# Inverse norms on ScalarE, a new issue order, and cleared-tile matmuls in a fused transformer kernel

### Which function is being tuned?

```python
x = _layernorm(x + _L0_attn_ref(x, ...))       # x: 8 x 256 x 128
# _L0_ffn_ref, for each of 6 layers, on shift_tokens(x):
q, k, v = split(x @ Wqkv)                      # 16 heads of 64
q = q / maximum(norm(q), 1e-12) * q_scale      # k likewise
q, k = rotary(q), rotary(k)
out = softmax(mask(q @ k.T * 8)) @ v           # a block of 32 tokens sees 64 keys
x = out @ Wo + x
x = (a * gelu(gate)) @ W2 + b2 + x             # a, gate from layernorm(x) @ W1 + b1
# at the end
x = _layernorm(x + _L0_ffn_ref(x, ...))
```

### What was edited?

The inverse norms are made in another way: GpSimd clamps the sum of squares (`guard`), ScalarE takes logarithm, exponential and square (`guess_norm`), and VectorE does two steps in place of ten. The first attention is written out step by step in another order, with two banks for the projections in turn, and its weights and value bias are loaded in smaller parts in another order. A cleared tile is multiplied by itself at four places before the six layers. The transfers that lay out V are placed by beats, with the part that crosses from tile 0 to tile 1 apart. All beat tables are new, and `LAG` goes from 3076 to 2524.

```diff
-RSQRT_BITS = 0x5F3759DF
-CUBIC = 2
-NORM_OPS = 2 + 4 * CUBIC
-NORM_MULTIPLE = (8 / 3) ** CUBIC
+NORM_SCALE = 2.0 ** 16
+NORM_OPS = 2
+NORM_MULTIPLE = -2.0 / NORM_SCALE ** 0.5
+QKW_PARTS = (0, 2, 4, PAIRS)
+WARM_START, WARM_SUM, WARM_NORM, WARM_TURN = 9, 3, 9, 2
-LAG = 3076
+LAG = 2524
...
+GUARD = (1984, 2584), (1536, 4776)
+GUESS_NORM = (896, 2520), (928, 3312)
+NORM_STEPS = ((1096, 1680), (2104, 2328)), ((800, 976), (2536, 2768))
+LAY_OUT_V = 3528, 5880
+CROSS_V, NEXT_REST, NEXT_WQKV = 4576, 3112, 3824
...
+            load_qkw(0)
+            load_values(0)
+            load_qkw(1)
             sp.dma_start(lw, d["lw"]).then_inc(lw_in, 16)
+            load_qkw(2)
+            load_values(1)
...
+            def guard(l, t, h):
+                at = slice(HEADS * h, HEADS * h + HEADS)
+                pool.wait_ge(summed[t], 4 * l + 2 * h + 2)
+                nc.gpsimd.tensor_scalar(n2[t][:, at], n2[t][:, at], 1e-24, None, ALU.max).then_inc(guarded[t], 1)
...
+            def stay_busy(bank, times):
+                for _ in range(times):
+                    nc.tensor.matmul(bank[:, 0:PARTS], warm[:, :], warm[:, :], start=True, stop=True, skip_group_check=True)
...
+            pe.wait_ge(warm_cleared, 1)
+            stay_busy(psT[0], WARM_START)
             project1(0)
+            project1(1)
+            score_pair1(0)
             values1(0)
+            project1(2)
+            score_pair1(1)
...
+            stay_busy(psT[0], WARM_SUM)
-            for step in (deviations, turn_xn):
-                for t in range(TILES):
-                    step(0, t)
+            for t in range(TILES):
+                deviations(0, t)
+            stay_busy(psT[0], WARM_NORM)
+            for t in range(TILES):
+                turn_xn(0, t)
+            stay_busy(psT[0], WARM_TURN)
...
+            def guess_norm(l, t, h):
+                at = slice(HEADS * h, HEADS * h + HEADS)
+                use_table(EXP_SET)
+                act.wait_ge(guarded[t], 2 * l + h + 1)
+                nc.scalar.activation(log_n2[t][:, at], n2[t][:, at], ACT.Ln, scale=NORM_SCALE).then_inc(norm_logged[t], 1)
+                act.wait_ge(norm_logged[t], 2 * l + h + 1)
+                nc.scalar.activation(guess[t][:, at], log_n2[t][:, at], ACT.Exp, scale=-0.5).then_inc(norm_guessed[t], 1)
+                act.wait_ge(norm_guessed[t], 2 * l + h + 1)
+                nc.scalar.activation(guess2[t][:, at], guess[t][:, at], ACT.Square).then_inc(guess_squared[t], 1)
...
+            max_head1(0, 0)
             store_v1(0)
...
+                x, r, r2 = n2[t][:, at], guess[t][:, at], guess2[t][:, at]
                 if i == 0:
+                    dve.wait_ge(guess_squared[t], 2 * l + h + 1)
+                    op = nc.vector.scalar_tensor_tensor(out=r2, in0=r2, scalar=NORM_SCALE, in1=x, op0=ALU.mult, op1=ALU.mult)
                 else:
+                    dve.wait_ge(norm_ops[t], NORM_OPS * (2 * l + h) + 1)
+                    op = nc.vector.scalar_tensor_tensor(out=rn[t][:, at], in0=r2, scalar=-3.0, in1=r, op0=ALU.add, op1=ALU.mult)
                 op.then_inc(norm_ops[t], 1)
```

More of the change, by code:

```diff
@@ L79 @@
[L79 to L91, removed]
@@ L106 @@
-DEV_STEPS = (7208, 7232, 7408), (6792, 7208, 7264)
-LAST_DEV_STEPS = (3504, 3936, 4472), (1360, 3896, 4744)
+LAG = 2524
+PROJECT_QK = (0, 120, 1040, 1392), (288, 312, 640, 936)
+PROJECT_V = (1296, 1848), (584, 1504)
+TURN_QK = (2480, 3048, 3336, 3440), (1656, 2456, 3408, 4072)
+MASK = (2536, 3056), (1776, 4384)
+SCORE = (3400, 4144), (3312, 4592)
+SHIFT = (3456, 4184), (3632, 5016)
+TURN_P = (4160, 4888), (4528, 5048)
+PV = (4496, 5656), (4880, 5376)
+TURN_C = (5648, 6024), (5056, 5880)
+WO_AT = (6200, 6248), (6216, 6368)
@@ new lines @@
+CENTRE = 6680, 6664
+TURN_XN = 7296, 7136
+UP = (7408, 7520), (7800, 7808)
+DOWN = 7736, 7992
+SQUARE = (664, 688, 1392, 1648), (344, 360, 632, 1560)
+STORE_V = (1592, 2112), (840, 2152)
+STORE_QK = (2392, 3040, 3192, 3624), (2584, 3864, 4056, 4648)
+EXP = (3672, 5272), (4520, 5136)
+STORE_P = (4704, 5960), (4944, 5608)
+STORE_C = (6560, 6600), (5944, 6224)
+SQUARE_DEV = 7224, 6544
+GELU = 7952, 7144
+ROTATE = (176, 760, 1736, 2096), (0, 256, 1216, 3016)
+SUM_SQUARES = (344, 544, 1408, 1768), (1, 64, 304, 1664)
@@ new lines @@
+MAX = (2848, 3832), (3336, 4656)
+SUM_WEIGHTS = (3776, 4712), (3912, 5072)
+RECIP = (4000, 5248), (4896, 5376)
+NORM_CTX = (4352, 5840), (5128, 5544)
+RESID = 6304, 6120
+NORMAL = 7088, 6809
+GAIN = 7552, 6928
+HIDDEN = 7688, 7216
+OUT = 7864, 7536
+ADD = (1488, 2288, 2632, 3704), (1680, 3392, 5432, 6288)
+SCALE_QK = (2289, 2568, 3312, 3784), (2280, 4392, 5456, 6504)
+LAST_CENTRE = 944, 7992
+LAST_SQUARE_DEV = 7176, 5200
+LAST_NORMAL = 6960, 7736
+LAST_SUM = 224, 1064
+GUARD = (1984, 2584), (1536, 4776)
@@ L242, in both @@
             return [sb(f"{name}{t}", shape) for t in range(TILES)]
-        n2, rn, guess = both("n2", [PARTS, 2 * HEADS]), both("rn", [PARTS, 2 * HEADS]), both("guess", [PARTS, HEADS])
-        product = both("product", [PARTS, HEADS])
+        n2, log_n2, guess, guess2, rn = (both(name, [PARTS, 2 * HEADS]) for name in ("n2", "log_n2", "guess", "guess2", "rn"))
         nm, sums, rinv = both("nm", [PARTS, HEADS]), both("sums", [PARTS, HEADS]), both("rinv", [PARTS, HEADS])
@@ L253, in postln_kernel @@
         y, yo = xg, xn
-        x_in, params_in, consts_in, vb_in, scales_in = sem("x_in"), sem("params_in"), sem("consts_in"), sem("vb_in"), sem("scales_in")
-        qkw_in, vw_in, lw_in = [sem("qkw_in0"), sem("qkw_in1")], sem("vw_in"), sem("lw_in")
+        x_in, params_in, consts_in, scales_in = sem("x_in"), sem("params_in"), sem("consts_in"), sem("scales_in")
+        qkw_in, vw_in, vb_in, lw_in = [sem(f"qkw_in{i}") for i in range(len(QKW_PARTS) - 1)], sems("vw_in"), sems("vb_in"), sem("lw_in")
         wqkv_in, rest_in = sems("wqkv_in"), sems("rest_in")
@@ L260, in postln_kernel @@
         y_stored = sems("y_stored")
[L262 removed]
+        cleared, warm_cleared, halves_ready, tables_ready, qb8_ready, gains_ready = sem("cleared"), sem("warm_cleared"), sem("halves_ready"), sem("tables_ready"), sem("qb8_ready"), sem("gains_ready")
         proj1, v1_done, qk1_stored, v1_stored = sem("proj1"), sem("v1_done"), sem("qk1_stored"), sem("v1_stored")
@@ L274, in postln_kernel @@
         scored, maxed, shifted, exped, sums_done, pv_done, recip_done, ctx_ready = (sems(n) for n in ("scored", "maxed", "shifted", "exped", "sums_done", "pv_done", "recip_done", "ctx_ready"))
-        norm_ops = sems("norm_ops")
+        guarded, norm_logged, norm_guessed, guess_squared, norm_ops = (sems(n) for n in ("guarded", "norm_logged", "norm_guessed", "guess_squared", "norm_ops"))
         wo_done, ln_in, centred, csq_done, logged, guessed, dev_ops, xn_done, xn_turned, xg_done = (
@@ L328, in _, with cross_v @@
                 load_rest(l)
+            def cross_v(l):
+                sp.wait_ge(cleared, 1)
+                need(sp, pv_done[1], 2 * l)
+                sp.wait_ge(v_stored[0], 2 * l + 2)
+                for a in range(2):
+                    sp.dma_start(Vw[1][HEAD * a:HEAD * a + WINDOW, 0, a], V[0][PARTS - WINDOW:PARTS, a]).then_inc(v_in[1], 16)
             def lay_out_v(l, t):
                 sp.wait_ge(cleared, 1)
+                if t == 0:
+                    need(sp, pv_done[0], 2 * l)
                 sp.wait_ge(v_stored[t], 2 * l + 2)
-                need(sp, pv_done[t], 2 * l)
                 for a in range(2):
@@ L339, in lay_out_v, with beat @@
                     if t == 1:
-                        sp.wait_ge(v_stored[0], 2 * l + 2)
-                        sp.dma_start(Vw[1][at:at + WINDOW, 0, a], V[0][PARTS - WINDOW:PARTS, a]).then_inc(v_in[1], 16)
                         sp.dma_start(Vw[1][at + WINDOW:at + LOOK, 0, a], V[1][0:WINDOW, a]).then_inc(v_in[1], 16)
-            for l in range(LAYERS):
-                lay_out_v(l, 0)
-                if 1 <= l < LAYERS - 1:
-                    for t in range(TILES):
-                        sp.wait_ge(w2_done[t], l)
-                    load_rest(l + 1)
[L350 to L354, removed]
+            def beat(l, t, s):
+                if s == LAY_OUT_V[t]:
+                    lay_out_v(l, t)
+                if t == 1 and s == CROSS_V:
+                    cross_v(l)
+                if t == 1 and s == NEXT_REST and 1 <= l < LAYERS - 1:
+                    for k in range(TILES):
+                        sp.wait_ge(w2_done[k], l)
+                    load_rest(l + 1)
+                if t == 1 and s == NEXT_WQKV and l < LAYERS - 2:
+                    for k in range(TILES):
+                        sp.wait_ge(proj_done[k], 4 * l + 4)
+                        sp.wait_ge(projv_done[k], 2 * l + 2)
                     load_wqkv(l + 2)
+            over_beats(beat, lambda t, s: None)
             for t in range(TILES):
@@ L394, in _ @@
         def _(pe):
+            def stay_busy(bank, times):
+                for _ in range(times):
```

(215 more changed lines are left out.)

72 lines of the change are left out of this document (19 added, 53 removed).

### What did one profiled run look like?

One profiled execution on the slowest core, in us unless ns is written; L12 is line 12 of the kernel. 1 busy time (PEld: TensorE's weight loads), 2 busy tenths in 40 slices (PEclk: granted clock), 3 DMA queues, 4 the chain that ended last, 5 costly groups with the idle time before them and its releaser, 6 DMA issues.

```text
span 334.3 us, 7331 instructions; the slowest of 8 cores (328.6 to 334.3 us)
## 1 busy us (share of the span) xinstructions
PE 276.4 (83%) x2702; PEld 184.8 (55%) x2726; DVE 256.1 (77%) x730; ACT 204.6 (61%) x453; POOL 127.7 (38%) x113
## 2 busy tenths in 40 slices
PE   2798966688898988998898898988989898898662
PEld 1455532245665656656475655765547665476552
DVE  0277536589889898798987989879999799996624
ACT  2276842256684776847768487584885756866434
POOL 9353000555404565035650346523356324554000
PEclk9999995599999999999999999999999999998987
DMA  6999000030550333602427015271061300304000
GB/s 147 306 309 330 27 0 0 0 83 15 127 190 2 95 131 89 227 2 68 156 70 249 3 41 182 65 212 43 15 209 44 84 2 3 94 17 112 1 2 16
DMA packets 10691, 31.51 MB, mean 94 GB/s; under 512 B 2080, under 2 KB 2848, under 8 KB 9120
## 3 DMA queue, kind: packets, MB, share of 16 engines
q1 hardware_dynamic: 10656, 31.04, 31.1%
HBM read 19.89 MB, written 0.13 MB: 60 GB/s over the span
## 4 chain that ended last, share of the span: by engine, by line
PE 61%; ACT 14%; DVE 13%; issue 6%; DMA 3%; SPq 1%; DVEq 0%; ACTq 0%
PE psT L496 8%; PE psC L556 7%; PE psB L481 5%; PE psA L481 4%; PE psC L490 4%; PE psB L520 4%; PE psB L539 4%; DMA arena<-vb_dram 3%; PE psC L571 3%; PE psA L520 3%; PE psA L565 3%; PE psB L565 3%; ACT arena L698 2%; PE psC L496 2%; PE psC L462 2%
## 5 line engine op out<-in xcount | busy, mean ns | idle before, releaser
L377 POOL TENSOR_TENSOR arena<-arena 128x512 f32<-128x512 f32 x48 | 61.0, 1271 | 89.0 <-DVE arena L838 88.4
L382 POOL TENSOR_TENSOR arena<-arena,rn 128x512 f32<-128x512 f32 x48 | 49.8, 1042 | 78.4 <-DVE rn L865 77.0
L496 PE MATMUL psT<-ident,arena 128*128 128x128 f32 x288 | 43.0, 275 | 11.2 <-POOL arena L382 8.3
L496 PEld LDWEIGHTS psT<-ident,arena 128*128 128x128 f32 x288 | 33.3, 141 | 27.7 <-ACT arena L684 14.8
L844 DVE TENSOR_REDUCE n<-arena 128x8 f32<-128x512 f32 x48 | 32.0, 677 | 2.5 <-ACT arena L675 2.5
L618 ACT ACT_TABLE_LOAD x25 | 32.1, 1283 | 1.2 <-PEq L1004 0.7
L481 PE MATMUL psA<-wqkv,XS 128*128 128x512 f32 x48 | 28.0, 667 | 3.9 <-issue 2.1
L490 PE MATMUL psC<-wqkv,XS 128*128 128x512 f32 x48 | 26.3, 632 | 2.5 <-DVE arena L838 2.5
L692 ACT COPY kT<-psT 64x512 f32<-64x512 f32 x48 | 27.9, 581 | 0.1
L684 ACT COPY arena<-psT 128x512 f32<-128x512 f32 x24 | 14.1, 586 | 21.8 <-PE psT L496 21.1
L481 PE MATMUL psB<-wqkv,XS 128*128 128x512 f32 x48 | 26.9, 644 | 0.0
(11 more groups left out here) (108 smaller groups left out, 588.3 us busy)
## 6 DMA issues: line engine op xcount, KB each, us to landing
wqkv<-wqkv_dram SPq DMA_DIRECT2D x6, 1536.0 KB, 7.9
Vw<-arena SPq DMA_DIRECT2D x72, 128.0 KB, 2.4
rest<-rest_dram SPq DMA_DIRECT2D x6, 1045.0 KB, 5.4
Vw<-arena SPq DMA_DIRECT2D x24, 64.0 KB, 2.1
arena<-qkw_dram SPq DMA_DIRECT2D x1, 768.0 KB, 10.5
scales<-scales_dram SPq DMA_DIRECT2D x1, 768.0 KB, 12.5
arena<-vw_dram SPq DMA_DIRECT2D x1, 512.0 KB, 6.1
arena<-vb_dram SPq DMA_DIRECT2D x1, 512.0 KB, 11.4
```

What stands on the lines that cost most here:

```text
L377: nc.gpsimd.tensor_tensor(qs[t][j], qs[t][j], qc[t][j % 2], ALU.add).then_inc(added[t], 1)
L382: nc.gpsimd.tensor_tensor(heads(qs[t][j]), heads(qs[t][j]), rn[t][:, HALF_HEADS * j:HALF_HEADS * j + HALF_HEADS].unsqueeze(2) .to_broadcas ...
L496: mm = nc.tensor.transpose(bank[:, 128 * c:128 * c + 128], source[:, 128 * c:128 * c + 128], ident[:, :])
```

### What were the times without the change?

| | |
|---|---|
| median of 3 runs | 335.1 us (334.75 to 336.12) |
| profiled execution | 336.07 us, span of its slowest core 334.3 us |
| spans of the 8 cores | 328.6 to 334.3 us |
| TensorE matmul busy | 276.4 us (83%) |
| VectorE busy | 256.1 us (77%) |
| ScalarE busy | 204.6 us (61%), with 25 table loads of 1283 ns |
| GpSimd busy | 127.7 us (38%) |
| chain that ended last | TensorE 61%, ScalarE 14%, VectorE 13%, issue 6%, DMA 3% |

### What was predicted before the run?

It took the six layers as dominant, with VectorE near its limit and TensorE also seldom free. From 335.1 us it took 9 (layers), 3 (lag), 4 and 4 (first attention) and 2 (clock): about 313 us, range 303 to 325.

### Did it help?

Run time went down by 4.2%.

The changed kernel takes 320.7 us (median of 4 runs, 318.76 to 322.0) against 335.45 us before (4 runs, 334.75 to 336.12): a ratio of 0.958, with a 95% interval of 0.954 to 0.961. The profiled execution took 320.24 us, and its slowest core had a span of 318.5 us.

What follows compares the result with a forecast made beforehand.

Steps and rivals of the forecast that it cites:

- the clock's 2 us: Around the layer norm before the layers: cleared matmuls fill pauses after which the clock was at half; some 2 us back.
- A quarter to a third of VectorE's relief becomes time, 9 us in all: Six layers: 32 of 40 norm steps off VectorE, some 5.4 us per layer, giving 1.5 us per layer, 9 in all.
- The lag gives 3 us at the end: End of the kernel: the shorter lag ends tile 1 about 3 us sooner.
- The first attention wins 4 + 4 us: Before the layers: exponentials start some 4 us sooner; a new order wins 4 us where pairs wait for maxima.
- The cleared tile gives back 2 us, as VectorE bounds much of that stretch: After the layer norm: filled pauses avoid the half clock; only some 2 us, since VectorE bounds much there too.
- The way to a slower end: Norm chain over GpSimd, ScalarE and VectorE, each in fixed order, stalls behind other work; about 338 us; slower 0.04.
- The price of 338 us: If the norm chain stalls: 2 us more on each half-layer of scaled keys, less the gain before the layers.

### Why was the prediction right in its range, and wrong in its terms?

The forecast was 313 us with a range of 303 to 325; measured were 320.7 us, a gain of 14.75 us where 22 were forecast. The main cause of the gain is that each layer became shorter, 40.74 us in place of 42.87: between the slowest cores of the two traces, 12.0 of 15.8 us lie in the last five layers, 1.5 of them because one layer was longer on the slowest core before. It takes the new order and the lighter VectorE together. With eight of VectorE's ten norm steps left out and nothing else changed, the old kernel kept layers of 42.85 us and took 335.4 us. With small VectorE products added to the new order (in a kernel that also loads its projection weights in four parts), nothing waiting for them, a layer went from 40.73 to about 47.75 us and more, and the kernel from 313.8 to 363.0 us. Which part of the new order does it (the beats of the engines, the shorter lag, the transfers of V) was not taken apart. That the sum came into its range is partly luck: on the slowest core the layers gave 12.0 us where 9 were put down, the end 2.5 for 3, the start of the layers 0.1 for 8, and the first layer, for which only the clock's 2 us were put down, 1.2.

- **"A quarter to a third of VectorE's relief becomes time, 9 us in all" had the wrong rule.** VectorE was busy 37.8 of 42.9 us per layer, and that was read as a limit. It was not one: the chain of waits of the old order ran through TensorE (29.9 of 42.9 us), ScalarE's stores, an exponential and a table load of 1.2 us, and the relief lay beside it. In the new order no table load of a layer is in the chain, and 7.2 us more of VectorE's work made a layer 7.0 us longer. The relief itself was 4.1 us of busy time per layer and not the 5.4 us of the prediction (32 steps of 0.17 us). Leaving eight of ten steps out of the old kernel took off 4.75 us; in the new one a small step of the layer norm took 640 ns on average in place of 219, 0.8 us per layer. On core 0 five layers gave 10.1 us. The two kernels that put one norm method into the other's order took 420.7 and 369.0 us, so neither part has a value of its own to be added up. Whether an order laid out for the old norms could also beat 42.87 us was not tried.
- **The first layer was missing from the sum, but for the clock.** From its first matmul to tile 0's first feed-forward output it took 34.6 us in place of 40.9, so 6.3 us were won there, 2.1 of them the layer's general gain. The new order spaces the first layer's matmuls less: before the change TensorE was busy 1.55 us between 60 and 64 us, at half clock, and after it, even without the cleared tile, 3.83 us at full clock. Here too it takes the lighter VectorE: with the ten steps back in the new order this stretch took 44.1 to 46.7 us. The slowest core kept only 1.2 us of the 6.3, as TensorE paused there (below).
- **"The lag gives 3 us at the end" was near in its mechanism, and too large in its effect.** Tile 1 follows tile 0 by 13.2 us in place of 15.8, but the stretch after tile 0's last feed-forward output became only 1.4 us shorter on core 0, and 2.5 us between the slowest cores. No run changed the lag alone.
- **"The first attention wins 4 + 4 us" was mis-sized.** With the cleared tile's share it won 2.3 us on the mean core and nothing on the slowest. With the old first attention put back into the changed kernel, the layers began at 53.0 us on the mean core in place of 50.2. The exponentials did begin some 6 us sooner on the slowest core (9.9 against 15.9 us). Then the weights of pairs 2 and 3, now queued behind value weights and bias, came at 13.7 us, after a wait of 3.4 us. The clock fell to half twice on this core (0.51 from 16 to 18 us, 0.50 from 32 to 34 us), and two copies of VectorE took 2.1 us longer than before because they now ran beside GpSimd (below). A queue of small loads was taken as if each came when it was wanted. Over all runs of the two kernels the new first attention took at most about 1 us off the mean span of a core, and nothing off the slowest.
- **"The cleared tile gives back 2 us, as VectorE bounds much of that stretch" was about right.** In the kernel that loads its projection weights in four parts, leaving the tile's matmuls out gave 315.5 us instead of 313.8, with intervals that overlap. The mean span of a core grew by 0.8 to 1.9 us, and the part of the first layer by 0.6 us. The clock recovered by 56 us without the tile, and VectorE was busy about 3.7 us or more of every 4 from there to 68 us, so the reason given fits the run.
- **TensorE's pause was not foreseen.** On two of eight cores TensorE stood still for 3.5 us in the first layer and then ran at half clock, 6.2 us lost in all. The likely cause is that its own instructions came late, behind a load of 1536 KB of weights: a packet of 16 KB that the other cores have 17.8 to 19.4 us after the first matmul of the layers came at 24.6 and 25.0 us there. With that load in four parts spread over the layer, no core paused and the kernel took 313.8 us. This is most of the distance between the measured time and the forecast. The forecast would thus have hit that kernel's time with terms that are not the right ones.
- **The way to a slower end was real, and did not happen.** The norm chain over three engines does stall when its links stand in the wrong places: layers of 58 us in the old order. In the new order the table of beats avoids it: ScalarE waited 1.3 us in two layers for GpSimd's clamp. The price of 338 us, from 2 us more on each half-layer, does not add up either: 2 us on each of 24 half-layers of the two tiles is 48 us, on 12 it is 24, and with 10 us taken off for the first attention and the clock that gives 349 us or more.

### What carries over to other kernels?

An engine that is busy 88% of a repeated stage isn't what bounds it until its work is in the chain of waits. Leave the work out in one run before counting its removal as time. When a method and an order change together, ask which resource the new order leans on, and lighten or load that resource alone. A metric that takes the slowest core is set by what goes wrong on one or two of them: compare the same stretch on all cores, and look for pauses with no releaser beside large loads.

### What did the runs show of the hardware?

- **Instructions share the DMA engines with the data.** The trace has 22 packets of one instruction queue with 0.36 MB, so 16 KB each. Where the packet that is due 1 us after the issue of a 1536 KB load came 7 us after it, TensorE stood still for 3.5 us; where it came 1 us after, not at all. Being late does not always stop it: 3.4 us late behind a load of 384 KB it cost nothing. That this queue carries TensorE's instructions fits one more run: leaving out the cleared tile's matmuls, which changes TensorE's program alone, moved its packets on core 0 from 17.8, 25.8 and 36.2 us after the first matmul of the layers to 14.1, 23.4 and 32.6 us, and those of the other instruction queue only from 32.8 and 42.2 to 33.7 and 43.0 us. The Trainium skill, page "Runtime: NRT & Kernel Launch", section "Instruction fetch mechanics", says that instruction memory is refilled in blocks of 16 KiB and that crossing a block is "mostly hidden". The size agrees with this trace; hidden it was not on the two cores that paused. On core 4 the data queue kept the 16 DMA engines busy in the microsecond of the packet (104.0%). That the late packet is the one TensorE needed is inferred from its time and from the run with smaller loads; no record names the engine it was for.
- **VectorE slows beside GpSimd when both work from SBUF.** While GpSimd made its tables (from 25.0 us on core 4), VectorE's copy of 128x128 took 1256 ns (211 ns before the change, when GpSimd was idle), that of 128x1024 1769 ns (681 ns), and the scaling of V 1220 ns (about 290 ns). The kernel before shows it too: three scalings of V between 21.5 and 27.9 us, while GpSimd made its tables, took 1039 to 1358 ns. Reductions from PSUM kept their 680 ns. Groups of VectorE from 25 to 33 us:

```profile
L884 DVE TENSOR_TENSOR Vs<-arena,rinv 128x128 f32<-128x128 f32 x2 | 2.4, 1220 | 0.1
...
L871 DVE TENSOR_REDUCE nm<-psT 128x2 f32<-128x512 f32 x2 | 1.3, 676 | 0.0
L858 DVE CAST ident_h<-ident 128x128 bf16<-128x128 f32 x1 | 1.3, 1256 | 0.0
```

  The Trainium skill, page "GPSIMD Engine Reference", section "Specifications", says that GpSimd's SBUF interfaces are shared with VectorE, with contention when VectorE has two SBUF inputs or runs in a 2-port mode. This trace agrees, with a factor of 2.6 to 6.
- **A pause costs more than its length.** On core 4, after 3.5 us without a matmul, the clock stood at 1.2 GHz from 80 to 86 us, and the loss was 6.2 us.
